# First attention of a two-layer model in passes over four neighbouring sequences, with projections ahead of numerators and one bias product for four output tiles

## The chip, the cores and the metric

The kernel runs on one core of a Trainium2 chip. The metric is the device time of one execution in microseconds, the median of several runs. One further execution was recorded by the hardware profiler; its rows are quoted below. TensorE (PE, with PEld for its weight loads) multiplies into PSUM, VectorE (DVE) and ScalarE (ACT) read PSUM and work on SBUF, GpSimd (POOL) issues indirect transfers, SyncE (SP) the others. Each engine executes its own list in program order and waits for semaphores.

## The reference

Two layers of attention and a mixture of experts over 8 sequences of 1024 tokens of width 128. The change touches the first attention alone, and the routing of the first mixture that runs beside it. What is computed there, for each sequence (the row normalisations ahead of attention and mixture and the residual additions are part of the model):

```python
q, k, v = proj(Wq, bq), proj(Wk, bk), proj(Wv, bv)      # 16 heads of 8
q_kern, k_kern = _kernel_exp(q), _kernel_exp(k)         # exp(x - max over the head)
kv = jnp.einsum('bhsd,bhse->bhde', k_kern, v)
k_sum = jnp.sum(k_kern, axis=2)
denom = jnp.einsum('bhqd,bhd->bhq', q_kern, k_sum) + 1e-06
y = jnp.einsum('bhqd,bhde->bhqe', q_kern, kv) / denom[..., None]
return y.transpose(0, 2, 1, 3).reshape(b, s, e) @ Wo.T + bo
...
gate_scores = jax.nn.softmax(jnp.einsum('btd,ed->bte', x, Wg), axis=-1)
topk_val, topk_idx = jax.lax.top_k(gate_scores, TOP_K)  # 2 of 8 experts
```

## The kernel before

The program has four stages, one after the other: the first attention with the routing of its rows to experts, the first mixture, the second attention, the second mixture. In the first stage a sequence is eight tiles of 128 tokens. The order on every engine is the order in which its function is written; semaphores named a0_... join the engines.

A pass, body(i, back, front) in each engine's function, finishes sequence i (back) and starts sequence f = i + 1 (front). In words:

- VectorE computes statistics of the rows, an inverse square root by an integer estimate and three iterations (rsqrt, 12 short dependent steps), and the normalised rows xn. TensorE transposes them (L1260 in transposes), ScalarE copies the transposes to xnT.
- TensorE projects a tile to queries, keys and values in one bank: a bias product (L1265, three rows of ones against three rows of bias) and the product itself (L1266), both in biased. The eight tiles are called P0 to P7 below. Two banks alternate, so P2 waits until VectorE has subtracted the maximum of P0 (less_maximum, L904 and L906) and ScalarE has copied its values.
- ScalarE takes exponentials of four tiles at a time, TensorE sums keys times values over the tiles (L1384) and transposes the queries. VectorE masks the sum to kvm (L918, L919).
- In the next pass TensorE multiplies queries by kvm, numerators and denominators at once (L1346); VectorE divides (L843 to L849) into y; TensorE transposes y and multiplies by the output matrix, one bias product for each tile (L1265, L1266); VectorE adds to the residual X (L865), takes statistics and roots and writes the normalised rows xn2 (L885).
- TensorE transposes xn2 and computes the gate logits (L1365). VectorE works through routing, in whose steps the maxima of the next sequence stand at the calls beside(k); TensorE's routing_sums count rows ahead of each (L1273 to L1280). The result is the index tile idx (L384), and GpSimd scatters the sequence's rows with 16 indirect transfers (L597).

There is one buffer xn2 and one idx for a sequence, so VectorE waits for a sequence's scatters before it writes the next xn2. Passes 1 to 6 are a loop on each engine.

## Time and profile before

| | us |
|---|---|
| median of 3 runs (lowest, highest) | 1781.63 (1774.25, 1799.1) |
| the profiled execution | 1770.11 |
| its span in the trace | 1768.3 |
| first attention, to the last write of idx | 404.2 |

### The profile page before, as it was taken

Reading aid. Unit: us, or ns where it says so; the run is one execution under the profiler, and the core shown is the slowest. Engines: PE = TensorE matmul, PEld = TensorE weight load, DVE = VectorE, ACT = ScalarE, POOL = GpSimd, SP = SyncE. Lnnn points to the kernel's source line nnn. Section 1 sums busy time; section 2 is a strip of 40 time slices with the busy share of each in tenths; the row PEclk is TensorE's granted clock in tenths of the full one; section 3 lists DMA queues with packets and bytes.
Section 4 is the critical chain, followed back from the end, with each engine's and each line's share of the span. In section 5 each row is a group of like instructions: output and inputs, shape, how many; then the busy total and the mean of one; then the engine's idle time right before and its main releaser. Section 6 shows DMA issues by size and latency. Waiting matters only on the chain.

```text
span 1768.3 us, 41337 instructions
## 1 busy us (share of the span) xinstructions
PE 1430.8 (81%) x13840; PEld 1094.7 (62%) x13840; DVE 1031.9 (58%) x3827; ACT 736.7 (42%) x2207; POOL 711.5 (40%) x768
## 2 busy tenths in 40 slices
PE   5777777772998884688788878788876799999998
PEld 2444445542877773455555555555565799999997
DVE  4556555552554444888888888888744222222258
ACT  1112111110222222667666666676643344444443
POOL 1033333333665553112344444444447055555510
PEclk9556565565999997799999999999987899999999
DMA  4000000003555552010111111111005577777766
GB/s 128 2 24 24 24 24 24 24 24 91 165 163 147 147 144 66 5 25 22 26 39 38 34 40 35 37 39 35 25 23 162 170 217 226 227 228 225 225 194 178
DMA packets 151514, 163.46 MB, mean 92 GB/s; under 512 B 20019, under 2 KB 122299, under 8 KB 151378
## 3 DMA queue, kind: packets, MB, share of 16 engines
q1 hardware_dynamic: 133970, 127.79, 26.1%
q0 software_dynamic: 17408, 33.87, 5.5%
q8 instruction: 84, 1.38, 0.3%
q14 instruction: 52, 0.43, 0.1%
HBM read 116.96 MB, written 46.70 MB: 93 GB/s over the span
## 4 chain that ended last, share of the span: by engine, by line
PE 40%; issue 23%; POOL 16%; ACT 8%; DVE 6%; POOLq 4%; DVEq 2%; DMA 1%; SPq 0%
PE bank L1266 11%; POOL ys L609 8%; ACT score L727 7%; POOL xs L597 4%; PE bank L1421 4%; PE bank L1401 4%; PE bank L1451 3%; PE bank L1415 3%; POOLq L214 3%; PE bank L1265 3%; POOL xs L633 2%; PE bank L1260 2%; PE bank L1314 2%; PE bank L1303 2%; PE bank L1365 1%
## 5 line engine op out<-in xcount | busy, mean ns | idle before, releaser
L1303 PE MATMUL bank<-XC,WT 128*128 128x256 f32 x1408 | 342.6, 387 | 20.1 <-DVE XC L964 20.1
L609 POOL DMA_INDIRECT ys<-YT,spot x288 | 285.0, 990 | 92.9 <-issue 92.9
L1303 PEld LDWEIGHTS bank<-XC,WT 128*128 128x128 f32 x1408 | 258.1, 193 | 55.3 <-DVE XC L964 26.6
L625 POOL TENSOR_SCALAR_AFFINE_SELECT score<-score 128x2048 f32<-128x2048 f32 x64 | 140.0, 2187 | 367.6 <-ACT score L727 367.6
L664 ACT ACTIVATE HT<-bank,WT 128x256 f32<-128x256 f32 x416 | 174.4, 470 | 232.2 <-PE bank L1303 229.6
L932 DVE TENSOR_TENSOR YT<-bank,BT 128x256 f32<-128x256 f32 x176 | 74.5, 424 | 321.5 <-DMA ys<-YT,spot 192.1
L1314 PEld LDWEIGHTS bank<-WT,HT 128*128 128x128 f32 x1664 | 202.6, 192 | 5.5
L1314 PE MATMUL bank<-WT,HT 128*128 128x128 f32 x1664 | 202.9, 275 | 0.0
L217 POOL TENSOR_TENSOR word<-word 1x1 f32<-1x1 f32 x152 | 27.9, 183 | 429.0 <-DVE idx L384 254.0
L1266 PE MATMUL bank<-WA,xnT 128*128 128x384 f32 x256 | 167.7, 748 | 0.1
L662 ACT ACTIVATE SG<-bank,WT 128x256 f32<-128x256 f32 x144 | 60.4, 471 | 218.4 <-PE bank L1303 218.4
L633 POOL DMA_INDIRECT xs<-xn,idx x128 | 127.8, 998 | 47.8 <-issue 30.9
L597 POOL DMA_INDIRECT xs<-xn,idx x128 | 124.8, 975 | 37.9 <-issue 37.9
L727 ACT ACTIVATE score<-bank 128x512 f32<-128x512 f32 x256 | 132.2, 603 | 17.6 <-PE bank L1401 17.6
L1291 PE MATMUL bank<-K,XT 128*128 128x128 f32 x352 | 71.6, 286 | 59.0 <-DMA XT<-xs 58.3
L1467 PE MATMUL bank<-K,xn 128*128 128x128 f32 x64 | 20.2, 316 | 115.0 <-ACT score L727 97.8
L1265 PEld LDWEIGHTS bank<-brow,ones 3*128 3x128 bf16 x256 | 24.0, 94 | 126.0 <-issue 68.0
L1260 PE MATMUL bank<-K,xn 128*128 128x128 f32 x128 | 33.1, 429 | 80.6 <-DVE xn L885 60.7
L673 ACT ACTIVATE qT<-bank 128x512 f32<-128x512 f32 x48 | 28.6, 597 | 163.4 <-PE bank L1260 163.2
L964 DVE COPY XC<-bank 128x256 f32<-128x256 f32 x176 | 73.4, 418 | 36.9 <-PE bank L1291 35.3
L956 DVE SCALAR_TENSOR_TENSOR HT<-bank,WT,SG 128x256 f32<-128x256 f32 x144 | 62.9, 479 | 54.7 <-ACT SG L662 54.6
L1265 PE MATMUL bank<-brow,ones 3*128 3x384 bf16 (+2 forms) x256 | 81.7, 319 | 15.2 <-ACT xnT L698 11.1
(222 smaller groups left out, 2772.2 us busy)
## 6 DMA issues: line engine op xcount, KB each, us to landing
WT<-w_exp SPq DMA_DIRECT2D x88, 514.5 KB, 3.8
XT<-xs SPq DMA_DIRECT2D x144, 130.0 KB, 2.8
WT<-w_exp SPq DMA_DIRECT2D x72, 258.5 KB, 2.7
got<-ys SPq DMA_DIRECT2D x64, 128.0 KB, 2.8
BT<-b_out SPq DMA_DIRECT2D x89, 64.0 KB, 4.1
ys<-YT,spot POOLq DMA_INDIRECT x288
X<-x_in SPq DMA_DIRECT2D x8, 512.0 KB, 4.1
xs<-xn,idx POOLq DMA_INDIRECT x256, 2.3
```

The lines of the kernel that those rows point to most:

```text
L597: g.indirect_dma_start(xs[n], bass.IndirectOffsetOnAxis(idx[:, t, c:c + 1], 0), xn2[:, t, 0:XW], None).then_inc(s(f"a{n}_scat"), 16)
L609: g.indirect_dma_start(ys[n], bass.IndirectOffsetOnAxis(spot[m][:, a_:a_ + 1], 0), YT[u][:, a_, :], None, bounds_check=2 * TOKENS - 1, oob ...
L625: g.affine_select(out=all_scores, in_=all_scores, compare_op=ALU.is_ge, fill=0.0, base=0, pattern=[[0, H], [1, P]], channel_multiplier=-1)\
L633: g.indirect_dma_start(xs[1], bass.IndirectOffsetOnAxis(idx[:, slot(i, t), c:c + 1], 0), xn2[:, slot(i, t), 0:XW], None).then_inc(s(f"a1_s ...
L664: last_ = a.activation(HT[u][:, cc, :], hp[:, c, :], ACT.Gelu_apprx_tanh, bias=bias)
L727: last = a.activation(score[:, t % 2, g, :, :].rearrange("p h c -> p (h c)"), banks[g][:, :], ACT.Square, scale=1.0 / DH)
L932: v.tensor_tensor(YT[u][:, :, :], banks[6 + u][:, 0:ROWS].rearrange("p (a d) -> p a d", d=D), bt[:, :].unsqueeze(1).broadcast_to([P, ROWS ...
L964: v.tensor_copy(XC[u], banks[u][:, 0:ROWS]).then_inc(s(f"b{n}_cols{u}"), 1)
L1265: pe.matmul(dst, ones3[:, :], brow[:, col:col + n], start=True, stop=False)
L1266: return pe.matmul(dst, lhsT, rhs, start=False, stop=True)
L1303: last = pe.matmul(hp[:, c, :], WT[m][:, P * cc:P * (cc + 1)], XC[u], start=True, stop=True)
L1314: last = pe.matmul(banks[6 + u][:, D * a_:D * (a_ + 1)], HT[u][:, c, P * a_:P * (a_ + 1)], rhs, start=(c == 0), stop=(c == chunks - 1))
```

## The change

The pass now covers four neighbouring sequences, body(i, norm, project, attend, route): normalise sequence i + 2, project i + 1, attend i, route i - 1. There are eleven passes, i from -2 to 8, written out without a loop. xn2, idx and the scatter semaphores have two turns. Banks are laid anew: projections in 0 and 1, every transpose in 2 and 3, numerators in 4 to 7 (gate logits and counts in the unused columns of 6, keys times values in those of 7), output halves in 4 and 5. An output half has one bias product of 512 columns, the bias row read four times, and then four products that add to it. The steps of the root (root(k)) and the additions and statistics stand beside the routing steps in beside(k).

```diff
-        def each_pair(eng, body):
-
-
-            body(-1, False, True)
-            body(0, True, True)
-            with eng.Fori(1, SEQS - 1) as i:
-                body(i, True, True)
-            body(SEQS - 1, True, False)
+            return [(s(f"a0_scat{u}"), 16 * T) for u in range(2)] if n == 0 else [(s(f"a1_scat{t}"), 32) for t in tiles]
+
+        def passes(body):
+
+            for i in range(-2, SEQS + 1):
+                body(i, i + 2 < SEQS, 0 <= i + 1 < SEQS, 0 <= i < SEQS, 0 <= i - 1 < SEQS)
...
-            v.tensor_copy(xn2[:, 0:T, D + 1], lr[:, 3, :])
+            v.tensor_copy(xn2[:, turn:turn + T, D + 1], lr[:, 3, :])
...
-            v.tensor_tensor(pos, banks[7][:, 256:256 + T * E].rearrange("p (t e) -> p t e", e=E),
+            v.tensor_tensor(pos, banks[6][:, 352:352 + T * E].rearrange("p (t e) -> p t e", e=E),
...
-            for signal, count in scattered(0):
-                wait_earlier(v, signal, count * i)
-            v.tensor_copy(idx[:, 0:T, 0], lr[:, 4, :])
-            v.tensor_copy(idx[:, 0:T, 1], lr[:, 5, :]).then_inc(idx_ready, 1)
+            v.tensor_copy(idx[:, turn:turn + T, 0], lr[:, 4, :])
+            v.tensor_copy(idx[:, turn:turn + T, 1], lr[:, 5, :]).then_inc(idx_ready, 1)
...
+            def scatter(i):
+                g.wait_ge(s("a0_idx"), i + 1)
...
+                if project:
+                    for half in range(2):
+                        evac(half, xnT, s("a0_t1"), f, s("a0_xT"))
+                value(0)
+                value(1)
+                if route:
+                    for half in range(2):
+                        evac(half, qT, s("a0_t4"), i - 1, s("a0_x2T"))
+                evac_y(0)
+                if route:
+                    a.wait_ge(s("a0_dmax"), i)
                     a.activation(lg[:, 0], lg[:, 4], ACT.Exp).then_inc(s("a0_p"), 1)
...
+                value(2)
+                evac_y(1)
+                value(3)
+                powers(0)
+                value(4)
+                evac_q(0)
+                for t in range(5, T):
+                    value(t)
+                powers(1)
+                evac_q(1)
+            passes(body)
...
+                def early():
+                    if project:
+                        less_maximum(0)
+                        less_maximum(2)
+                        v.drain()
+                        less_maximum(1)
+                        less_maximum(3)
+                    if attend:
+                        denominators(0)
+                    v.drain()
+                    if not attend:
+                        return
+                    invert(0)
+                    denominators(1)
+                    v.drain()
+                    quotients(0)
+                    invert(1)
+                    v.drain()
+                    quotients(1)
+
+                def beside(k):
+                    if project and k in maxima:
+                        less_maximum(maxima[k])
+                    if attend and k in attention:
+                        attention[k]()
+                    if norm and k == 2:
+                        stats1()
+                    if norm and k == 3:
+                        moments_of(0)
+                    if (norm or attend) and k >= 11:
+                        root(k - 11)
+
+                maxima = {0: 4, 1: 5, 3: 6, 4: 7, 6: 8, 7: 9, 9: 10, 10: 11, 11: 12, 12: 13, 13: 14, 14: 15}
+                attention = {5: lambda: add_attention(0), 6: lambda: stats2(0), 8: lambda: add_attention(1),
+                             9: lambda: stats2(1), 10: lambda: moments_of(T)}
+
...
+                early()
+                v.drain()
+                if route:
+                    routing(v, i - 1, banks[6][:, 288:288 + T * E].rearrange("p (t e) -> p t e", e=E), beside)
                 else:
                     for k in range(2 * T):
...
+                        beside(k)
                         v.drain()
...
                 v.drain()
...
+                for k in range(5, 12):
+                    if norm or attend:
+                        root(k)
+                        v.drain()
...
+                if attend:
+                    turn = T * (i % 2)
+                    if i >= 2:
+                        v.wait_ge(s(f"a0_scat{i % 2}"), 32 * T * (i // 2))
+                    v.tensor_copy(xn2[:, turn:turn + T, 0], K[:, C_TOKEN + T * i:C_TOKEN + T * i + T])
+                    for t in tiles:
+                        last = v.tensor_scalar(xn2[:, turn + t, 1:D + 1], X[:, T * i + t, :], mv[:, T + t, 0:1],
+                                               rs[:, 0, T + t:T + t + 1], ALU.subtract, ALU.mult)
+                        if t % 4 == 3:
+                            last.then_inc(s("a0_ln2"), 1)
+                v.drain()
+            passes(body)
...
+            def body(i, norm, project, attend, route):
                 f = i + 1
...
+
+                def project_tile(t):
+                    if not project:
+                        return
+                    if t == 0:
+                        pe.wait_ge(s("a0_xT"), 2 * f + 1)
+                    elif t == 4:
+                        pe.wait_ge(s("a0_xT"), 2 * f + 2)
                     if t >= 2:
                         pe.wait_ge(s("a0_qsub"), T * f + t - 1)
                         pe.wait_ge(s("a0_v"), T * f + t - 1)
...
+                    biased(banks[t % 2][:, 0:3 * D], xnT[:, P * t:P * (t + 1)], WA[0][:, 0:3 * D],
                            R_QKV0, 3 * D).then_inc(s("a0_qkv"), 1)
...
+
...
+                def output(half):
+                    if not attend:
+                        return
+                    pe.wait_ge(s("a0_yT"), 2 * i + half + 1)
+                    pe.matmul(banks[4 + half][:, :].rearrange("p (t d) -> p t d", d=D), ones3[:, :],
+                              brow[:, R_O0:R_O0 + D].unsqueeze(1).broadcast_to([3, 4, D]),
+                              start=True, stop=False, skip_group_check=True)
+                    for t in range(4):
+                        k = 4 * half + t
+                        last = pe.matmul(banks[4 + half][:, D * t:D * (t + 1)], qT[:, P * k:P * (k + 1)],
+                                         WA[0][:, 3 * D:4 * D], start=False, stop=(t == 3), skip_group_check=True)
+                    last.then_inc(s("a0_o"), 1)
+
+                def keys_values(half):
+                    if not project:
+                        return
                     pe.wait_ge(s("a0_exp"), 2 * f + half + 1)
                     pe.wait_ge(s("a0_v"), T * f + 4 * half + 4)
                     for t in range(4 * half, 4 * half + 4):
...
+                        last = pe.matmul(banks[7][:, 288:288 + D + 1], qk[:, t, D:2 * D], val[:, t, :],
+                                         start=(t == 0), stop=(t == T - 1), skip_group_check=True)
                     if half == 1:
                         last.then_inc(s("a0_kv"), 1)
...
+                    if attend:
+                        pe.wait_ge(s("a0_yT"), 2 * i + half + 1)
+                    else:
+                        pe.wait_ge(s("a0_xT"), 2 * f + half + 1)
+                    transposes(lambda t: qk[:, t, 0:D], half, s("a0_t2"))
+
+                def flip_rows(half):
+                    if not project:
+                        return
+                    if f > 0:
+                        pe.wait_ge(s("a0_qT"), 2 * i + half + 1)
+                    pe.wait_ge(s("a0_ln1"), 2 * f + half + 1)
+                    transposes(lambda t: xn[:, t, :], half, s("a0_t1"))
+
+                def numerators():
+                    if not attend:
+                        return
+                    pe.wait_ge(s("a0_kvm"), i + 1)
+                    pe.wait_ge(s("a0_qT"), 2 * i + 2)
+                    for c in range(4):
+                        for t in range(2):
+                            last = pe.matmul(banks[4 + c][:, (D + H) * t:(D + H) * (t + 1)],
+                                             qT[:, P * (2 * c + t):P * (2 * c + t + 1)], kvm[:, :],
+                                             start=True, stop=True, skip_group_check=True)
+                        last.then_inc(s("a0_num"), 1)
+
...
+                def gates():
+                    if not route:
+                        return
+                    if attend:
+                        pe.wait_ge(s("a0_y"), (T // 2) * i + 3)
+                    for t in tiles:
+                        if t % 4 == 0:
+                            pe.wait_ge(s("a0_x2T"), 2 * (i - 1) + t // 4 + 1)
+                        last = pe.matmul(banks[6][:, 288 + E * t:288 + E * (t + 1)], qT[:, P * t:P * (t + 1)],
+                                         WG[0][:, :], start=True, stop=True, skip_group_check=True)
+                    last.then_inc(s("a0_gate"), 1)
+
+                flip_rows(0)
+                flip_rows(1)
+                project_tile(0)
+                project_tile(1)
+                numerators()
+                flip_x2()
+                project_tile(2)
+                gates()
+                flip_y(0)
+                project_tile(3)
+                flip_y(1)
+                output(0)
+                project_tile(4)
+                output(1)
+                keys_values(0)
+                project_tile(5)
+                if route:
+                    routing_sums(banks[6], 352, s("a0_mask"), i - 1, s("a0_pre"))
+                project_tile(6)
+                project_tile(7)
+                keys_values(1)
+            passes(body)
```

Removed lines are shown at the start only; the functions before are printed above. Left out of the cut: flip_y and flip_x2, which transpose y and xn2 by halves as flip_rows does xn, the unchanged steps of routing, and functions that hold the former lines of VectorE under new names.

TensorE, the turn inside a pass from the last output tile through the transposes of xn2 and xn to P1, before (K holds the identity that transposes, WG0 is the gate matrix, brow the bias rows; ISA and REGISTER_ALU rows are bookkeeping of the loop):

```order
L1266 MATMUL bank3<-WA0,qT 128x128
L1260 MATMUL bank0<-K,xn2 128x128 x4
L1260 MATMUL bank1<-K,xn2 128x128 x4
L1258 ISA
L1260 MATMUL bank5<-K,xn 128x128 x4
L1258 REGISTER_ALU
L1260 MATMUL bank6<-K,xn 128x128 x4
L1365 MATMUL bank7<-WG0,qT 128x8 x8
L1265 MATMUL bank2<-brow,ones3 128x384
L1266 MATMUL bank2<-WA0,xnT 128x384
L1265 MATMUL bank3<-brow,ones3 128x384
L1266 MATMUL bank3<-WA0,xnT 128x384
```

The same engine at the head of a pass now, from the transposes of xn through P0 and P1:

```order
L1306 MATMUL bank2<-K,xn 128x128 x4
L1306 MATMUL bank3<-K,xn 128x128 x4
L1311 MATMUL bank0<-brow,ones3 128x384
L1312 MATMUL bank0<-WA0,xnT 128x384
L1311 MATMUL bank1<-brow,ones3 128x384
L1312 MATMUL bank1<-WA0,xnT 128x384
L1449 MATMUL bank4<-kvm,qT 128x144 x2
L1449 MATMUL bank5<-kvm,qT 128x144 x2
L1449 MATMUL bank6<-kvm,qT 128x144 x2
L1449 MATMUL bank7<-kvm,qT 128x144 x2
L1306 MATMUL bank2<-K,xn2 128x128 x4
L1306 MATMUL bank3<-K,xn2 128x128 x4
```

The transposes of xn2 and the gates no longer stand in front of P0; P0, P1 and the numerators stand ahead of them.

TensorE at the output products before, the middle four of the eight tiles, two of each half:

```order
L1265 MATMUL bank2<-brow,ones3 128x128
L1266 MATMUL bank2<-WA0,qT 128x128
L1265 MATMUL bank2<-brow,ones3 128x128
L1266 MATMUL bank2<-WA0,qT 128x128
L1265 MATMUL bank3<-brow,ones3 128x128
L1266 MATMUL bank3<-WA0,qT 128x128
L1265 MATMUL bank3<-brow,ones3 128x128
L1266 MATMUL bank3<-WA0,qT 128x128
```

And now, from the second half of the y transposes:

```order
L1306 MATMUL bank3<-K,y 128x128 x4
L1409 MATMUL bank4<-brow,ones3 128x512
L1414 MATMUL bank4<-WA0,qT 128x128 x4
L1311 MATMUL bank0<-brow,ones3 128x384
L1312 MATMUL bank0<-WA0,xnT 128x384
L1409 MATMUL bank5<-brow,ones3 128x512
L1414 MATMUL bank5<-WA0,qT 128x128 x4
L1424 MATMUL bank7<-val,qk 128x129 x4
L1306 MATMUL bank2<-K,qk 128x128 x4
```

Eight bias products of 128 columns became two of 512, and P4 stands between the halves.

VectorE at the turn of a pass before, from the last maximum through kvm to the first quotients:

```order
L904 TENSOR_REDUCE mx<-bank3 128x32
L906 TENSOR_TENSOR qk<-bank3,mx 128x256
L918 TENSOR_TENSOR kvm<-bank4,K 128x128
L919 TENSOR_SCALAR kvm<-K,bank4 128x16
L306 UNCONDITIONAL_BRANCH
L306 ISA
L843 TENSOR_SCALAR den<-bank5 128x32
L842 REGISTER_ALU
L843 TENSOR_SCALAR den<-bank6 128x32
L846 RECIPROCAL den<-den 128x64
L849 TENSOR_TENSOR y<-bank5,den 128x256
```

VectorE at the turn now, from the normalisation of xn through xn2 and kvm (L937, L938) to the first denominators:

```order
L955 TENSOR_SCALAR xn<-X,mv,rs 128x128 x8
L963 COPY xn2<-K 128x8
L965 TENSOR_SCALAR xn2<-X,mv,rs 128x128 x8
L937 TENSOR_TENSOR kvm<-bank7,K 128x128
L938 TENSOR_SCALAR kvm<-K,bank7 128x16
L893 TENSOR_REDUCE mx<-bank0 128x32
L893 TENSOR_REDUCE mx<-bank1 128x32
L895 TENSOR_TENSOR qk<-bank0,mx 128x256
L895 TENSOR_TENSOR qk<-bank1,mx 128x256
L838 TENSOR_SCALAR den<-bank4 128x32
L838 TENSOR_SCALAR den<-bank5 128x32
L842 RECIPROCAL den<-den 128x64
```

The first four maximum steps moved between kvm and the denominators, and both normalisations moved ahead of kvm.

## Rows read from the trace of the kernel before

**Rows 1.** The page, part 2: granted clock in tenths, 40 slices of 44.2 us

```profile
PEclk9556565565999997799999999999987899999999
```

**Rows 2.** One pass: us; busy (instructions) of PE, PEld, DVE, ACT, POOL; clock; DMA

```profile
90.00:136.50 46.50, 37.33 (x151) 22.70 (x151) 26.82 (x119) 8.84 (x19) 15.43 (x17) 0.60 0.07 24
```

**Rows 3.** Tile idx: ns min/median/max of one, first and last start

```profile
L384 DVE CAST idx<-lr x8: 165/166/168, 85.2 to 404.2; 128x8 int32<-128x8 f32 x8
```

**Rows 4.** Waits from 0 to 430 us: total us, times, longest

```profile
PE bank L1260 <- DVE xn L885: 60.7, 8, 8.7
DVE lr L322 <- PE bank L1365: 33.4, 8, 4.4
```

**Rows 5.** Timeline of TensorE at the low clock: start, us, operation, count

```profile
50.78 0.28 PE L1265 MATMUL bank<-brow,ones 3*128 3x128 bf16 x1
...
51.72 0.28 PE L1265 MATMUL bank<-brow,ones 3*128 3x128 bf16 x1
...
108.71 4.19 PE L1260 MATMUL bank<-K,xn 128*128 128x128 f32 x16 [7.38 <-DVE xn L885]
...
112.69 3.42 PE L1365 MATMUL bank<-WG,qT 128*128 128x8 f32 x16
...
118.05 0.50 PE L1265 MATMUL bank<-brow,ones 3*128 3x384 bf16 x1
...
120.06 0.50 PE L1265 MATMUL bank<-brow,ones 3*128 3x384 bf16 x1
...
132.59 1.93 PE L1384 MATMUL bank<-val,qk 128*128 128x129 f32 x8
```

**Rows 6.** Timeline of TensorE at the high clock, and the routing sums

```profile
135.15 1.16 PE L1384 MATMUL bank<-val,qk 128*128 128x129 f32 x8
...
136.14 0.60 PE L1260 MATMUL bank<-K,qk 128*128 128x128 f32 x4
...
136.94 2.22 PE L1346 MATMUL bank<-kvm,qT 128*128 128x144 f32 x16 [0.20 <-DVE kvm L919]
...
159.11 1.85 PE L1365 MATMUL bank<-WG,qT 128*128 128x8 f32 x16
160.89 0.33 PE L1265 MATMUL bank<-brow,ones 3*128 3x384 bf16 x1
...
162.00 0.50 PE L1265 MATMUL bank<-brow,ones 3*128 3x384 bf16 x1
...
171.90 0.40 PE L1273 MATMUL bank<-mask,prefix 128*128 128x8 bf16 x8
...
172.67 0.50 PE L1265 MATMUL bank<-brow,ones 3*128 3x384 bf16 x1
```

**Rows 7.** Short stretches, TensorE alone: us, busy us (instructions), clock, DMA

```profile
96.00:98.00 2.00, 2.00 (x10) 0.79 0.19 65
118.00:120.00 2.00, 2.00 (x4) 0.50 0.00 0
134.00:136.00 2.00, 1.97 (x14) 0.82 0.20 67
158.00:159.00 1.00, 1.00 (x7) 0.70 0.00 0
162.00:163.00 1.00, 1.00 (x3) 0.51 0.00 0
```

**Rows 8.** Timeline of VectorE: two root steps and the normalisation

```profile
105.55 0.18 DVE L202 SCALAR_TENSOR_TENSOR rs<-rs 128x16 f32<-128x16 f32 x1
105.80 0.18 DVE L204 TENSOR_TENSOR rs<-rs 128x16 f32<-128x16 f32 x1
...
107.54 2.13 DVE L885 TENSOR_SCALAR xn<-X,mv,rs 128x128 f32 x8
```

**Rows 9.** Timeline of VectorE: the first and the last kvm

```profile
42.41 0.23 DVE L919 TENSOR_SCALAR kvm<-K,bank 128x16 f32<-128x16 f32 x1
...
372.80 0.27 DVE L919 TENSOR_SCALAR kvm<-K,bank 128x16 f32<-128x16 f32 x1
```

269 lines of the change are left out of this document (101 added, 168 removed), and 4 rows, old and new, of the table S.

## The prediction

> **What bounds the kernel now.** I read the slices of the page first. The granted TensorE clock is near its upper level of 2.4 GHz in most slices, and the first ten slices, about 442 us, are the ones where it is mostly at the lower level of 1.2 GHz [rows 1]. They are the first attention, the only stage that the diff touches, so everything below is about it. The row of the index tile dates the stage: the last write of idx comes at 404.2 and the first at 85.2, so seven sequences take 319.0 us, 45.6 us each [rows 3]. GpSimd's scatters of a sequence follow each write.
>
> Next the stretch view: in the pass from 90.0 to 136.5 TensorE is busy for 37.33 us, VectorE for 26.82, ScalarE for 8.84, GpSimd with the scatters for 15.43, at a clock of 0.60 [rows 2]. GpSimd is no bound, nor would it be in a pass of 30 us, and its scatters behind the last idx stay as they are. Nobody is busy throughout; the waits say why. TensorE waits in front of the transposes of the normalised rows 60.7 us in 8 waits, 7.6 each (VectorE adds the output, takes statistics and roots and normalises), and VectorE waits 33.4 us in 8, 4.2 each, for the gate logits [rows 4]. The two engines take turns, and TensorE works mostly at the low clock. Both are attacked by the change: the work of four neighbouring sequences is laid side by side.
>
> **TensorE's work of one pass, term by term.** At the low clock [rows 5]: a projection tile recurs after 2.01 us (118.05 to 120.06), eight make 16.1; 16 transposes take 4.19, the 32 of a pass 8.4; the gate logits 3.42; keys times values 1.93 per half, 3.9. The numerators are not shown at this clock; priced like keys times values by their columns (1.93/8 x 144/129 = 0.27) the 16 instructions give 4.3. An output tile with its own bias product recurs after 0.94 us (50.78 to 51.72), eight make 7.5. After the change a half has one bias product of 512 columns and four products in a row. The trace has no such bias product; by its 384-column row (0.50 [rows 5]) I estimate 0.67, no less than the 0.28 of the 128-column form. For four products in a row the nearest row is keys times values (1.93), so an output half costs 2.6 and both 5.2. The bias edit alone saves 2.3 us of TensorE time in a pass at this clock. The routing sums take 0.77 (171.90 to 172.67 [rows 6]). Sum after: 16.1 + 8.4 + 3.4 + 3.9 + 4.3 + 5.2 + 0.8 = **42.1 us**.
>
> At the high clock [rows 6]: projection tile 1.11 (160.89 to 162.00), eight 8.9; four transposes 0.60, 32 make 4.8; gates 1.85; keys times values 2.3; numerators 2.22; outputs 2 x (0.44 + 1.16) = 3.2, the bias again by its 384-column row (0.33); sums 0.8. Total **24.1 us**.
>
> **VectorE's work of one pass** hardly changes: the 26.82 us of [rows 2], and between two dependent steps 0.07 us (a root step of 0.18 recurs after 0.25 [rows 8]). About 30 such gaps remain in the new order, 2.1 us. VectorE therefore needs about 29 us, with no wait.
>
> So a pass lies between 29 us (VectorE, if TensorE runs high) and 42 us plus waits (TensorE, if low), against 45.6 now. **The clock decides**.
>
> **Which part will run high?** In [rows 5, 7] the clock stays at 0.50 for projections, one after the other, though TensorE has no gap there: 118 to 120 is busy for 2.00 of 2.00 us at 0.50. It rises each time soon after keys times values begins (132.59, and the window from 134 has 0.82) and once in the transposes ahead of the gates (158 to 159: 0.70). It falls during output products with a bias each (96 to 98: 0.79) and once behind the gates and one projection tile (162 to 163: 0.51). What ran while it rose was transposes and products without small bias products between them. In the new order such work is spread through the pass: eight row transposes lead it, numerators and eight more transposes stand together, the output halves and keys times values follow each other, and at most two projection tiles stand in a row except near the end. I expect rises at numerators and at keys times values, and a fall behind the gates. That leaves low: half of the numerators (2.1), P0 and P1 (4.0), both transposes of y (2.1), P3 and P4 (4.0), the outputs (5.2); together 17.4 of 42.1 us. So about 0.6 of the work, in low-clock terms, runs high: 42.1 - 0.6 x (42.1 - 24.1) = 31.3 us.
>
> A rule of the Trainium skill bears on this: TensorE: Matmul & The Clock Gate, section "HAM oscillation — how this bites in real kernels", says that idle gaps let the clock fall and that a kernel keeps it high by leaving none. The projections of [rows 5, 7] speak against it as a sufficient condition: no gap, and 0.50. By the rule the new pass, nearly without gaps, would run high from end to end; its time is that of the second rival below.
>
> **Waits in the new pass.** VectorE's last step, a root chain of seven steps (1.8 us) and two normalisations of eight (2.13 each [rows 8]), stands between the last maximum and the next kvm. Over it TensorE has the second half of keys times values, four transposes of queries and eight of rows; the exponential ahead of them and the copy behind are not covered. I take 2 us, bounded by nothing and by the 6.1 us of the whole step. The quotients, which the gates now wait for, lie under the row transposes, P2 and the numerators' tail. The second xn2 buffer takes the wait for the scatters away: two passes cover 15.43 us of GpSimd [rows 2]. Pass: **33 us**.
>
> **The sum** against the profiled execution (1770.11 us; span 1768.3 and 1.8 around it). First kvm: 42.41 now [rows 9]; the first half of keys times values with its transposes goes between P4 and P5 (1.93 + 1.05) and the normalisation of the next rows stands ahead (2.13 and part of the roots): 48. Pass 0 has no gates, no transposes of xn2 and no sums: 42.1 - 6.3 = 35.8 low, 24.1 - 3.9 = 20.2 high, mixed 26.4, with the 2 us 28. Passes 1 to 5: 5 x 33 = 165. Pass 6 has no statistics and normalisation of another sequence: 29. The end: from the last kvm to the last idx 31.4 us now (372.80 to 404.2 [rows 3, 9]), with the routing of sequence 6 folded between its steps, about 37. Together 307 instead of 404.2: **97 us less**, 1673 in the profiled execution. That execution lies 11.5 us below the median of the runs, which I take as the base: 1781.6 - 97 = **1685 us**. What follows the last idx keeps its instructions and I count it at nothing.
>
> **Rivals.**
> Partly low: the rises come only at keys times values, as now, so 0.25 of the work runs high. Pass 42.1 - 4.5 + 2 = 39.6; 48 + 33 + 198 + 36 + 38 = 353, 51 us less, 1731. For it: each rise but one in the trace is there. Against: numerators and transposes are of the same kind, and now stand together.
>
> High throughout: TensorE's 24.1 us lie under VectorE's 29, and with 1 us of waits a pass is 30: 48 + 26 + 150 + 27 + 35 = 286, 118 us less, 1664. Against it stands 0.50 in the gapless projections, and the gates, behind which the clock once fell. This is where the rule of the Trainium skill on the gate above would put it.
>
> Low throughout: 42.1 + 2.3 = 44.4 a pass; 48 + 38 + 222 + 42 + 40 = 390, 14 us less, 1768. No change that can be told: within 2% of 1781.6 (35.6 us), about what a measurement of this kernel can resolve. It would need the numerators and transposes not to raise the clock at all.
>
> Slower: two queues in program order hold each other up. VectorE's list has the quotients ahead of maximum 4 and the gates' maximum ahead of it too; TensorE's has P2, the gates and the y transposes in a row. If, at the low clock, VectorE's last step (6.1) lies open to TensorE and the wait for the gates keeps its present 4.2 [rows 4], a pass is 42.1 + 10 = 52 us, and 48 + 7 x 52 - 9 + 40 = 443, 39 us more, 1820. The break-even is a pass of 46.5 us, slower by 2% begins at 51.6. Against it: TensorE has row transposes, P0 and P1 over the last step.
>
> **How the numbers follow.** Forecast, 0.55 to 0.75 of the work high: 0.68. High throughout 0.12, partly low 0.10, low throughout 0.07, slower 0.03. Forecast, high and partly low are all faster by over 2%: 0.90; same 0.07; slower 0.03. The range runs from a little below the high rival to a little above the partly low one, 1660 to 1736; what it leaves out is the low and the slow case, 0.10, and some spread at either end.
>
> **What would show it.** The last idx at about 307; seven writes of idx some 33 us apart; a granted clock between 0.7 and 0.9 in the stage, with rises near the numerators (L1449) and near L1424 and falls near L1474 or in the output products; four output tiles behind one bias product at 1.2 to 2 us; TensorE's wait for the normalised rows below 3 us instead of 7.6; VectorE busy for over eight tenths. A clock of 0.5 throughout, waits of TensorE for y or of VectorE for L1474 above 4 us a pass, or a wait of POOL or xn2 for scatters would prove the steps wrong.

## The result, and the profile after

The changed kernel took 1663.18 us (median of 4 runs, 1659.49 to 1691.66), the kernel before 1780.84 beside it; the ratio is 0.9317, 95% interval 0.9231 to 0.9404. Faster, as forecast, and more so than the forecast's 1685. One of the four runs, 1691.66, was disturbed and is not in the ratio; disturbed too was the profiled execution (1716.0) of the run below that moves the normalisation xn alone to ScalarE. On another chip, later, the same two gave 1672.93 and 1771.74, ratio 0.946 (0.9392 to 0.9529).

The slices of the changed kernel's page, 41.6 us each. In the first six, up to 249 us, the granted clock is at eight tenths and more, where [rows 1] show five and six from the second slice on; in the seventh, with the end of the stage, it is at five:

```profile
PEclk9898895599999769899999999999879899999999
```

The row of idx (answers to [rows 3]), with the scatters that follow it and the row of kvm [rows 9]; first and last start stand behind the durations:

```profile
L573 POOL DMA_INDIRECT xs<-xn,idx x128: 952/958/1332, 102.0 to 318.6; - x128
...
L360 DVE CAST idx<-lr x8: 165/166/167, 101.5 to 292.4; 128x8 int32<-128x8 f32 x8
```

```profile
L937 DVE TENSOR_TENSOR kvm<-bank,K x8: 291/292/292, 47.6 to 256.2; 128x128 f32<-128x128 f32 x8
```

The last idx comes at 292.4 instead of 404.2, 111.8 us earlier. The last scatter comes at 318.6 instead of 424.8, 106.2 earlier: sequence 7's idx follows that of sequence 6 after 15.6 us (276.8 to 292.4), sooner than GpSimd is done with the sixteen scatters before, so the scatters behind the last idx take 26.2 us instead of 20.6. The span falls by 106.1 (1768.3 to 1662.2): everything behind the last scatter takes 1343.6, and took 1343.5. So in these two executions the whole gain lies in the first attention; that the rest agrees to 0.1 us is partly luck, since it took from 1328 to 1362 in other runs (see the end).

One steady pass, from kvm to kvm (answers to [rows 2]; TensorE, weight loads, VectorE, ScalarE, GpSimd, clock):

```profile
138.30:169.00 30.70, 25.06 (x147) 17.14 (x145) 24.94 (x120) 8.70 (x19) 15.78 (x17) 0.89 0.11 36
```

VectorE has nearly its old busy time (24.94 after 26.82), TensorE 12 us less by the clock and the bias products, and the pass is 30.7; in the kernel before, passes 1 to 5 took 46.9 on the mean, kvm to kvm. The waits up to the last scatter (total, times, longest; answers to [rows 4]):

```profile
PE bank L1424 <- ACT qk L660: 33.3, 15, 3.4
DVE mx L893 <- PE bank L1312: 22.6, 18, 4.6
PE bank L1306 <- DVE xn L955: 20.4, 2, 20.2
DVE lr L300 <- PE bank L1474: 17.0, 8, 4.5
```

TensorE's wait for the normalised rows is left once, with 20.2 of the 20.4 us, ahead of the first pass; VectorE's wait for the gates is halved. New is TensorE's wait for the exponentials, 3.4 us ahead of the second half of keys times values. The timeline of TensorE at that turn, where one pass goes over into the next:

```profile
158.66 0.32 PE L1311 MATMUL bank<-brow,ones 3*128 3x384 bf16 x1 [0.17 <-ACT val L655]
158.91 0.91 PE L1312 MATMUL bank<-WA,xnT 128*128 128x384 f32 x2
163.16 2.09 PE L1424 MATMUL bank<-val,qk 128*128 128x129 f32 x8 [3.35 <-ACT qk L660]
165.04 1.06 PE L1306 MATMUL bank<-K,qk 128*128 128x128 f32 x4
165.90 2.01 PE L1306 MATMUL bank<-K,xn 128*128 128x128 f32 x8
167.84 0.50 PE L1311 MATMUL bank<-brow,ones 3*128 3x384 bf16 x1
...
169.25 0.33 PE L1311 MATMUL bank<-brow,ones 3*128 3x384 bf16 x1
169.52 0.91 PE L1312 MATMUL bank<-WA,xnT 128*128 128x384 f32 x2
170.26 2.12 PE L1449 MATMUL bank<-kvm,qT 128*128 128x144 f32 x16
172.22 1.04 PE L1306 MATMUL bank<-K,xn 128*128 128x128 f32 x8
```

Keys times values takes 2.09 for eight products and the row transposes 2.01, the low clock's times; ahead of the wait and from 168.6 on the times are the high clock's. Stretches of the same kernel, TensorE alone (us; busy; clock), the last one from pass 1:

```profile
144.00:152.00 8.00, 7.90 (x48) 1.00 0.16 50
152.00:160.00 8.00, 5.70 (x44) 1.00 0.03 8
162.00:168.00 6.00, 4.84 (x21) 0.50 0.16 50
169.00:175.00 6.00, 5.84 (x37) 1.00 0.16 56
...
87.00:90.00 3.00, 3.00 (x10) 0.50 0.01 3
```

The first of these holds the gates and an output half, where I had forecast a fall. In passes 2 to 5 the clock falls once, in the wait for the second exponential, and rises 6.8 us later, after 5.4 us of TensorE work without a gap. So 24 of 30.7 us run high. Pass 1 is different: there the clock falls twice for some 3 us each, at the turn and, with TensorE busy throughout, from 86.7 on just behind the gates, as forecast. VectorE at the turn of the timeline above:

```profile
164.37 2.23 DVE L955 TENSOR_SCALAR xn<-X,mv,rs 128x128 f32<-128x128 f32 x8
...
166.53 2.17 DVE L965 TENSOR_SCALAR xn<-X,mv,rs 128x128 f32<-128x128 f32 x8
168.79 0.29 DVE L937 TENSOR_TENSOR kvm<-bank,K 128x128 f32<-128x128 f32 x1
169.00 0.23 DVE L938 TENSOR_SCALAR kvm<-K,bank 128x16 f32<-128x16 f32 x1
169.36 0.42 DVE L893 TENSOR_REDUCE mx<-bank 128x32 f32<-128x256 f32 x1
170.47 0.42 DVE L893 TENSOR_REDUCE mx<-bank 128x32 f32<-128x256 f32 x1 [0.68 <-PE bank L1312]
```

VectorE works from the last maximum into the first one of the next pass and waits only 0.68, for P1. Elsewhere in a pass it waits 1.71 for the gates and 0.41 for an exponential (both near 146).

**Theory A** from these rows: VectorE's list with its small gaps sets the pass of 30.2 us (mean of passes 1 to 5), and TensorE, mostly at the high clock, keeps step, at the turn by a hair. **Rivals**: TensorE's chain and its clock still set it (C); the wide bias product keeps the clock up (B).

### The profile page after: what moved, and what is told of

Same layout as the page of the kernel before. It is cut to its first block, busy times and chain, and to the rows that moved or that the text cites. A ratio compares the mean times of both kernels' runs of the same rounds, so it can differ in the third digit from the quotient of the medians.

```text
span 1662.2 us, 40836 instructions
## 1 busy us (share of the span) xinstructions
PE 1360.0 (82%) x13792; PEld 1071.7 (64%) x13792; DVE 1020.1 (61%) x3824; ACT 734.2 (44%) x2207; POOL 707.0 (43%) x760
## 3 DMA queue, kind: packets, MB, share of 16 engines
q1 hardware_dynamic: 133970, 127.79, 28.3%
## 4 chain that ended last, share of the span: by engine, by line
PE 31%; issue 25%; POOL 17%; DVE 10%; ACT 9%; POOLq 4%; DVEq 3%; DMA 1%; SPq 0%
POOL ys L585 10%; ACT score L724 7%; PE bank L1312 6%; PE bank L1531 4%; PE bank L1525 4%; PE bank L1511 4%; PE bank L1561 3%; POOLq L199 3%; POOL xs L608 2%; POOL xs L573 2%; PE bank L1311 2%; PE bank L1306 1%; POOL word L202 1%; PE bank L1543 1%; DVE X L1060 1%
## 5 line engine op out<-in xcount | busy, mean ns | idle before, releaser
L608 POOL DMA_INDIRECT xs<-xn,idx x128 | 126.4, 988 | 47.2 <-issue 30.9
L724 ACT ACTIVATE score<-bank 128x512 f32<-128x512 f32 x256 | 132.2, 603 | 17.4 <-PE bank L1511 17.4
L1312 PE MATMUL bank<-WA,xnT 128*128 128x384 f32 x256 | 129.5, 590 | 0.0
L1577 PE MATMUL bank<-K,xn 128*128 128x128 f32 x64 | 20.0, 313 | 114.8 <-ACT score L724 98.0
L1577 PEld LDWEIGHTS bank<-K,xn 128*128 128x128 f32 x64 | 9.1, 142 | 129.7 <-issue 108.8
L1075 DVE SCALAR_TENSOR_TENSOR recs<-recs 128x2 f32<-128x2 f32 x73 | 88.7, 1215 | 0.9
L1525 PE MATMUL bank<-score,vpad 128*32 128x128 f32 x2048 | 86.8, 322 | 0.3 <-DVE X L1183 0.3
L1337 PEld LDWEIGHTS bank<-K,XT 128*128 128x128 f32 x352 | 42.5, 144 | 67.2 <-DMA XT<-xs 64.1
```

The source lines that it names most:

```text
L608: g.indirect_dma_start(xs[1], bass.IndirectOffsetOnAxis(idx[:, slot(i, t), c:c + 1], 0), xn2[:, slot(i, t), 0:XW], None).then_inc(s(f"a1_s ...
L724: last = a.activation(score[:, t % 2, g, :, :].rearrange("p h c -> p (h c)"), banks[g][:, :], ACT.Square, scale=1.0 / DH)
L1075: v.scalar_tensor_tensor(e2, e1, -0.5 / scale, r, ALU.mult, ALU.mult)
L1312: return pe.matmul(dst, lhsT, rhs, start=False, stop=True)
L1337: last = pe.transpose(banks[u][:, P * a_:P * (a_ + 1)], XT[m][:, a_, 1:D + 1], ident)
L1525: last = pe.matmul(banks[6][32 * g:32 * g + 32, 0:P], vpad[:, t, g, 32 * hh:32 * hh + 32], score[:, t % 2, g, hh, :], start=(hh == 0), sto ...
```

## The experiments

Each was profiled beside the kernel before. Since the stages behind the first attention vary from run to run (see the end), I compare the last idx and the passes of the profiled executions first, and then the medians. Passes are from kvm to kvm; "last idx" is the start of its last write. The kernel before itself ranged over 25 to 36 us beside them, so a ratio to it says less than the passes do.

### Small bias products again

```diff
-                    pe.matmul(banks[4 + half]..., ones3, brow broadcast to 4 tiles, start=True, stop=False)
                     for t in range(4):
-                        last = pe.matmul(..., start=False, stop=(t == 3))
+                        last = biased(banks[4 + half][:, D * t:D * (t + 1)], qT[:, P * k:P * (k + 1)], ..., D)
```

> The changed kernel with the output halves as they were: a bias product for each of the four tiles. In the changed kernel's trace an output half takes 1.46 us (147.99 to 149.45); with eight small products at the high clock the trace of before shows 1.15 us for two tiles (378.35 to 379.50), so 2.3 a half and 1.7 more a pass. Theory A, that VectorE's own list sets the pass of 30.2 us: TensorE waits 5.6 us a pass, the longer halves go into that, passes stay 30 to 31, last idx 292 to 297, time 1664 to 1670. Rival B, that the wide bias product is what keeps the granted clock at 1.0 through the output halves (my forecast had them at 0.5): the clock falls there, passes grow to 33 or 34, last idx 308 to 315, time 1680 to 1687.

> The changed kernel with a bias product for each tile of an output half once more. Theory A and O: 1 to 5 us above the changed kernel beside it, passes of 30.3 to 31. Rival B, the wide product keeps the clock up in most executions: median 15 to 25 us above the changed kernel, and where the profiled execution is one of these, passes of 33 to 35 with the clock at 0.5 in the output halves or for more than one turn's length.

Last idx 296.7 both times, passes 1 to 5 of 30.6 on the mean, and the clock stays up through the output halves, as with the wide product. Stretch and timeline of the first run's profile, TensorE alone:

```profile
139.50:163.20 23.70, 20.71 (x130) 1.00 0.10 32
```

```profile
149.15 0.23 PE L1311 MATMUL bank<-brow,ones 3*128 3x128 bf16 x1
...
151.45 0.33 PE L1311 MATMUL bank<-brow,ones 3*128 3x384 bf16 x1
```

A half takes 2.3 us (149.15 to 151.45) at 1.00. B falls for the clock: in the profiled executions the wide product is worth 4 us in the stage. The medians say 1682.83 and 1686.26, the latter 13 above the changed kernel beside it where A said 1 to 5, and all six of these times lie above that kernel's six. The second profile has 23 us more than the first (last scatter 322.7 both times, span 1684.9 against 1662.0) behind the first attention, in code that is the same. Whether that is chance or follows from the edit stays open.

### The bias product alone, in the kernel before

```diff
                         for t in range(4):
-                            last = biased(banks[2 + half][:, D * t:D * (t + 1)], ..., R_O0, D)
+                            last = pe.matmul(banks[2 + half][:, D * t:D * (t + 1)], ..., start=False, stop=(t == 3))
```

with the one bias product of 512 columns ahead of the loop.

> The kernel before with one part of the change alone: one bias product for the four tiles of an output half. At the low clock the trace of before shows 0.94 us from tile to tile in an output half (99.59 to 100.53), 3.8 a half; the changed kernel's half at the low clock, from its early passes, is worth some 2.5 (an estimate, 1.46 at the high clock times the 3.8 to 2.3 of the small products). Theory A: both halves stand on the path from the quotients to the residual, so a pass loses up to 2.5 us and the last idx comes at 385 to 390 instead of 404, ratio 0.989 to 0.992. Rival H, the products are hidden: 402 to 406, ratio 1. Rival B, the wide product also keeps the granted clock up: 5 us a pass or more, last idx 360 to 375.

Last idx 385.7, passes of 43.6 to 44.4 but for one of 47.1; ratio 0.9826 (0.9748 to 0.9904), not clear of 2%. Theory A in the stage, as expected, with passes 2.6 us shorter on the mean of all seven. A half at the low clock in that trace:

```profile
138.70 0.60 PE L1353 MATMUL bank<-brow,ones 3*128 3x512 bf16 x1
139.24 2.08 PE L1358 MATMUL bank<-WA,qT 128*128 128x128 f32 x8
141.25 0.60 PE L1353 MATMUL bank<-brow,ones 3*128 3x512 bf16 x1
```

2.55 us. The same edit is worth 18.5 us of stage where TensorE is waited for and 4 where VectorE sets the pass.

### Passes written out, in the kernel before

```diff
-            body(0, True, True)
-            with eng.Fori(1, SEQS - 1) as i:
+            for i in range(SEQS - 1):
                 body(i, True, True)
```

GpSimd's loop over the sequences, which scatters their rows, is written out in the same way.

> The kernel before with its passes written out in place of the loop on each engine, nothing else. Theory A: nothing, last idx 402 to 406, ratio 1 within its interval. Rival: the loop's turn costs each engine a stretch at the pass boundary, 0.5 to 1 us a pass, last idx 397 to 401.

Last idx 405.4, nothing gained in the stage; the median was 1792.07, ratio 1.0085 (1.004 to 1.013), and the profiled execution (1769.17) doesn't show from where. The loop's removal gives no part of the gain.

### One turn of xn2

```diff
-                    if i >= 2:
-                        v.wait_ge(s(f"a0_scat{i % 2}"), 32 * T * (i // 2))
+                    turn = 0
+                    if i >= 1:
+                        v.wait_ge(s(f"a0_scat{(i - 1) % 2}"), 32 * T * ((i + 1) // 2))
```

idx has one turn as well.

> The changed kernel with one turn of xn2 and idx in place of two, so that VectorE waits at the end of a pass for the scatters of the sequence before. In the changed kernel idx comes 23 us into a pass (138.09 to 161.28) and the sixteen scatters take 20.6 us, the last of them some 2.4 more to land (median of the profile's row): xn2 can begin at 46 and the next kvm at 48 to 49. Theory K, the second turn is what lets the pass fall below the scatters' chain: passes of 47 to 50, as in the kernel before, last idx 395 to 430, time 1760 to 1795, ratio near 1. Rival L, the scatters are mostly done and the wait is short: 33 to 38, last idx 310 to 340, time 1685 to 1715.

Passes 1 to 5 of 47.2 to 49.7, last idx 416.5, ratio 1.0111 (1.002 to 1.0201). VectorE's longest wait in that trace (total, times, longest):

```profile
DVE xn L963 <- DMA xs<-xn,idx: 123.2, 7, 19.5
```

K. Without the second buffers the whole change is worth nothing: each pass then holds a routing and the scatters behind it, one after the other. That chain was as long as the pass already in the kernel before, where idx came at 85.2, VectorE began xn2 at 107.5 (its scatters had landed) and the next idx came at 132.2: 47.0 us. VectorE's waits for scatters, in the kernel before and then with the bias product alone (L217 is the step behind that wait):

```profile
DVE word L217 <- DMA xs<-xn,idx: 4.1, 4, 1.6
...
DVE word L217 <- DMA xs<-xn,idx: 9.7, 7, 2.9
```

In the kernel before, the scatters were the last to be waited for in four of seven passes, by at most 1.6 us; with 2.5 us taken off TensorE they were it in all seven. The second buffers in the old order, without the rest of the change, were not run; these 4.1 us don't suggest that they alone would gain much. The new layout of the banks was not run by itself either.

### Numerators ahead of P0 and P1

```diff
                 flip_rows(1)
+                numerators()
                 project_tile(0)
                 project_tile(1)
-                numerators()
```

and on VectorE the quotients ahead of the first maxima.

> The changed kernel with the numerators ahead of P0 and P1 on TensorE and the quotients ahead of the first maxima on VectorE, so one of the change's three named parts undone. Theory A: kvm comes after VectorE's whole tail, TensorE stands idle for it with its row transposes done, P0 begins 2.1 us later (sixteen products 2.12 at 170.26) and the first maxima wait for it behind the quotients; 1.5 to 3 us a pass, last idx 303 to 315, time 1675 to 1687. Rival F, the order is worth nothing since VectorE has the quotients to do in the meantime: last idx 291 to 296, time 1663 to 1668.

Last idx 314.0, passes 33.0 to 36.1, 4.5 us longer on the mean where A said 1.5 to 3; ratio 0.9558 (0.9473 to 0.9644). TensorE waits for kvm and then once more, and the clock stays low through the numerators (3.92 instead of 2.12); the timeline:

```profile
143.55 2.01 PE L1304 MATMUL bank<-K,xn 128*128 128x128 f32 x8
146.52 3.92 PE L1447 MATMUL bank<-kvm,qT 128*128 128x144 f32 x16 [0.96 <-DVE kvm L936]
```

The two orders together, TensorE's and VectorE's, are worth 22 us of the stage. A said nothing of the clock: the numerators alone lose 1.8 us a pass by it, and in this pass it falls again at the end of the gates (0.50 from 157 to 163).

### More work on VectorE

The loop of the eight normalisations of xn2 stands twice.

> The changed kernel with VectorE's eight normalisations of xn2 written twice, with the same result: 2.17 us more VectorE work in each pass that attends, behind xn and ahead of kvm. Theory A, VectorE's list sets the pass: 8 passes grow by 2.1 each, last idx 292 + 15 to 17 = 307 to 309, time 1678 to 1682. Rival C, the granted clock and TensorE's chain (exponentials, keys times values, transposes, P0) set it and VectorE only waits at the turn: 0 to 0.7 a pass, last idx 292 to 297, time 1664 to 1669.

Passes 1 to 5 of 31.5 to 32.4, 1.6 more on the mean for 2.17 more of work; last idx 305.4. Mostly A; the rest of the 2.17 came out of VectorE's waits for P0 and P1, which fell from 4.0 us in these five passes to 0.9. But of the 13.0 us by which the last idx comes later, 5.0 belong to pass 6 (31.8 instead of 26.8), in which the clock was low for longer, TensorE busy throughout:

```profile
244.00:253.00 9.00, 9.00 (x26) 0.50 0.09 30
```

### TensorE kept busy through part of its wait

```diff
                 project_tile(7)
+                if project and attend:
+                    for k in range(12):
+                        pe.transpose(banks[4][:, P * (k % 4):P * (k % 4 + 1)], ident, ident)
                 keys_values(1)
```

> The changed kernel with twelve transposes of the identity behind P7 in passes that project and attend, into bank 4, which nobody reads any more: they fill most of the 3.35 us in which TensorE waits for the second exponential, after which the granted clock is 0.5 for 6.8 us in every steady pass. Theory A with D, that this idle time is what lowers the clock: the clock stays at 1.0 at the turn, keys times values takes 1.2 instead of 2.09 and the row transposes 1.0 instead of 2.01, but VectorE's tail (roots, xn, xn2, kvm) is as long as before, so a pass gains the 0.68 us that VectorE waits for P1 and no more: last idx 287 to 292, time 1659 to 1664. Rival C, TensorE's clock sets the pass: 2 to 3 us less a pass, last idx 272 to 280, time 1644 to 1652. Rival E, the clock falls for another reason: it still falls once a pass, last idx 292 to 297.

Passes 1 to 5 took 29.6, 29.5, 29.6, then 32.8 and 31.8; last idx 290.4; ratio 0.935 (0.9273 to 0.9427). The first three gained 0.6, about what VectorE had waited for P1: A. C is out. The transposes took some 1.4 us of the wait (from 154.77) and left 2.04. In the fourth pass the clock was low at the start, from 159.2 to 169.4. It also fell at the end of the gates or just behind, as I had forecast, in three passes (at 111.4, 142.1 and 203.6); the first two of these falls cost nothing that the passes show (29.5 and 29.6), the third lasted to 213.8 in the fifth pass. Two stretches of that trace, TensorE alone:

```profile
136.00:142.00 6.00, 5.85 (x41) 1.00 0.17 56
...
142.20:145.50 3.30, 3.30 (x13) 0.50 0.13 40
```

### Normalisations on ScalarE, and a mere delay there

xn by eight activations with scale and offset, behind the second exponential; then xn2 too; then, in the changed kernel unaltered otherwise, eight copies that nobody reads in the same place:

```diff
                 powers(1)
+                if project and attend:
+                    for k in range(8):
+                        a.activation(spare[:, k, :], X[:, 0:4, :]..., ACT.Copy)
                 evac_q(1)
```

> The changed kernel with the eight normalisations of xn on ScalarE (scale and offset from one short VectorE step), behind the second exponential and ahead of the copy of the second query transposes. VectorE's tail at the turn is 2.0 us shorter (2.23 less a step of 0.2), ScalarE gets eight of some 0.28. Theory A, the turn is balanced between VectorE's tail and TensorE's chain at the low clock: TensorE's chain now ends last, a pass gains 0 to 0.7 us where the clock falls at the turn and up to 2 where it does not, last idx 284 to 293, time 1656 to 1665. Rival G, VectorE's list alone sets the pass: 2.0 a pass, last idx 276 to 280, time 1646 to 1652. Rival I, ScalarE's eight delay the copy that TensorE waits for: 1 to 2 us a pass more, last idx 300 to 306.

> As the run before, and the eight normalisations of xn2 on ScalarE too, in the next pass behind the copies of the row transposes. VectorE's list is 4.1 us shorter a pass than in the changed kernel. Theory A: TensorE's chain sets the pass, the further 2.1 us bring nothing: last idx within 2 us of the run with xn alone, time 1654 to 1665. Rival G, VectorE's list alone sets the pass: another 2 us a pass, last idx 262 to 268, time 1632 to 1640. GpSimd needs 20.6 us for a sequence's sixteen scatters, below every pass here, so it decides only behind the last idx.

> The changed kernel with eight copies of 128x512 on ScalarE behind the second exponential, read by nobody, in passes that project and attend: VectorE's work and TensorE's are as in the changed kernel, only the copy of the second query transposes comes some 0.9 us later (from 166.1 to about 167), as it did with the normalisation on ScalarE. Theory M, that the pass of 34.2 us there came from this delay through the granted clock (0.84 us of TensorE waiting between the halves of the row transposes, then 13.6 us at 0.5 instead of 6.8): passes of 33 to 35, last idx 308 to 320, time 1680 to 1692. Rival N, the delay costs its own length and the rest came of the moved work itself: 31 to 31.5, last idx 297 to 302, time 1668 to 1674.

All three: passes 1 to 5 of 34.1 to 34.4 on the mean, last idx 316.6, 317.5 and 313.7; ratios 0.9519, 0.9535, 0.9543. Four microseconds of VectorE's work less made the pass 4 us longer, and the delay alone does the same, so M. The delayed copy is ScalarE's L648. TensorE in the trace with the delay:

```profile
173.98 2.09 PE L1428 MATMUL bank<-val,qk 128*128 128x129 f32 x8 [3.35 <-ACT qk L661]
...
178.62 1.12 PE L1310 MATMUL bank<-K,xn 128*128 128x128 f32 x4 [0.84 <-ACT qT L648]
...
180.09 1.65 PE L1316 MATMUL bank<-WA,xnT 128*128 128x384 f32 x2
...
183.54 3.34 PE L1453 MATMUL bank<-kvm,qT 128*128 128x144 f32 x16
```

and its stretches:

```profile
172.00:186.00 14.00, 11.18 (x37) 0.51 0.16 50
186.00:206.00 20.00, 16.46 (x110) 1.00 0.06 21
```

A second wait of 0.84 us at the turn, and the clock is low for 13.7 us instead of 6.8, through P0, P1 and most of the numerators; with both normalisations moved, VectorE is done early and waits 5.4 us for P0. I had put the delay (rival I) at its own length.

### Statistics into the gates' wait

```diff
-                    if norm and k == 2:
-                        stats1()
...
                 early()
+                if norm:
+                    stats1()
```

> The changed kernel with VectorE's eight statistics of sequence i + 2 (1.64 us) ahead of the gates' maximum, where VectorE waits 1.71 us for the gates in each pass, and no longer in the middle of routing. Theory A, VectorE's list with its waits sets the pass: everything behind comes 1.6 us earlier, passes 28.5 to 29, last idx 281 to 285, time 1652 to 1656. Rival C, TensorE's chain sets it: 30.2 as before. Rival J, TensorE's idle time shifts and the granted clock falls for longer than 6.8 us a pass, as with the normalisation on ScalarE: passes of 32 to 35, last idx 300 to 320, time 1672 to 1692.

> The changed kernel itself, unaltered, another profiled execution on the chip of the next three. Theory O, the mostly high clock belongs to the change: passes 1 to 5 of 30 to 31, the clock at 0.5 for about 6.8 us at each turn, last idx 288 to 297, times 1655 to 1668 in nearly all executions. Rival P, it is one of several patterns that executions fall into: some executions with passes of 33 to 35, times spread over 20 us and more.

> The statistics of sequence i + 2 in the gates' wait once more, beside the changed kernel on the same chip. Theory A: 1.3 to 1.6 us a pass less, last idx 280 to 286, median 8 to 14 us below the changed kernel. Rival P: the difference is that of the patterns of the clock, medians within 5 us.

The first run: passes 28.3 to 29.8, mean 29.1, last idx 284.3, median 1649.65, ratio 0.934 (0.9248 to 0.9433). The wait for the gates is gone there:

```profile
169.84 1.64 DVE L863 BATCH_NORM_STATS2 stats<-X 128x6 f32<-128x128 f32 x8
171.64 0.22 DVE L300 TENSOR_REDUCE lr<-bank 128x8 f32<-128x64 f32 x1 [0.16 <-PE bank L1474]
```

On one chip with the changed kernel: 1655.07 against 1672.93 (0.9363, 0.9295 to 0.943, against 0.946, 0.9392 to 0.9529), last scatter 312.8 against 318.4. The intervals overlap a little. Last idx was earlier both times (284.3 and 286.8 against 292.4 twice). The first run bears out Theory A. The second does so only in part: its passes 1 to 5 took 30.8 on the mean against 30.5 beside it, three of them 31.4 to 32.2, two of these with 10 us more at the low clock, and its 5.6 us came from pass 0, pass 6 and the end. Of the 18 us between the medians the stage shows no more than that. The changed kernel showed the same passes as in its first profile (30.2 to 30.9, low for 6.8 us at each turn), so O for the passes. Its times spread over 21 us all the same, three of six above O's 1668, and one profile doesn't tell where.

### Two more on top

> Both together: the statistics ahead of the gates' maximum, and sixteen transposes of the identity behind P7, so that TensorE doesn't stand idle until the second exponential. Theory A with the clock's part as shown by the twelve transposes (29.6 where the clock stayed at 1.0): 28.0 a pass, last idx 268 to 278, time 1638 to 1648, below both kernels. Rival J, the clock falls elsewhere (behind the gates, as with twelve transposes at 142.1): some passes of 30 to 32, last idx 280 to 292, time 1650 to 1662.

> The statistics in the gates' wait, and the second exponential in two halves of two tiles, so that TensorE can take the keys and values and the query transposes of tiles 4 and 5 while VectorE still works at tile 7; its wait of 3.35 us becomes one of some 2 and one of 0.5. Theory A: VectorE's list sets the pass, the 1.3 us that it waits for P0 and P1 at the turn are what can go: 0.5 to 1.3 us a pass less than with the statistics alone, last idx 276 to 281. Rival M, two waits lower the clock for longer than one: passes of 30 to 34, last idx 290 to 312.

With sixteen transposes behind P7: passes of 28.2 to 28.8 where the clock stayed up at the turn, then one of 33.4; last idx 287.9, median 1658.2 (0.9421). With the second exponential halved: 30.7 to 31.9, last idx 296.2, median 1663.41 (0.9442). Neither beats the statistics alone; in both the clock falls in new places, as rivals J and M had it.

## Where the prediction was right, and the step that failed

The direction was right, and so was the claim that the clock decides. Which engine would set the pass was forecast wrongly, and so the size fell short: 0.9317 of 1781.6 us is 1659.9, just under the low end of the range.

- **What bounds the kernel**: right for the stage; all the gain is in the first attention. "GpSimd is no bound" holds for the new pass, but read from 15.43 us of busy time it missed the chain of idx, scatters and xn2, which was as long as a pass before (47.0 us, under "One turn of xn2").
- **The clock decides**: right, and it still does: 30 or 34 us a pass hang on waits of under 1 us.
- **The step that failed** is "about 0.6 of the work, in low-clock terms, runs high" with its list of low parts (half of the numerators, P0, P1, P3, P4, both transposes of y, the outputs) and "a fall behind the gates". Measured in passes 2 to 5: one fall a pass, in the wait for the second exponential. What I had counted as high there, the second half of keys times values and the row transposes, ran low, and of my list only part of P0 did. The fall behind the gates came in pass 1 alone. TensorE was busy for 25.06 us instead of 31.3, and so VectorE, not TensorE, sets the pass. So passes 1 to 5 took 151.0 us (78.47 to 229.44) instead of 165, 14 of the 14.6 by which the last idx came early. The rest cancels: first kvm 47.6 (48), pass 0 30.8 (28), pass 6 26.8 (29), end 36.2 (37).
- **The waits**: 2 us of TensorE's were added to its work, for the exponential above all. The wait is there, with 3.35 us, but in a pass that VectorE sets it lies beside VectorE's work; what counts is VectorE's own waits, 3.2 us in the pass shown (1.7 of them for the gates, which had no price).
- **The rule of the Trainium skill** (TensorE: Matmul & The Clock Gate, section "HAM oscillation — how this bites in real kernels"), that gaps lower the clock, is borne out where I set it aside: each fall in passes 2 to 5 lies in a gap, and one more gap of 0.84 us kept the clock low. My rows against it stand too, the projections at 0.50 without a gap. The experiments add two more: with twelve transposes the clock fell at 142.1, with TensorE busy for 5.85 of the 6 us before, and with more work on VectorE it stayed at 0.50 for 9 us with TensorE busy throughout. As the only condition, then, no; as the one to look for first, yes.
- **VectorE's floor**: 29 us estimated, some 1.5 too many. The shortest steady pass, 28.15 with the statistics moved and sixteen transposes, had VectorE busy for 24.96 and waiting for other engines for 0.6; the estimate had 26.82 of busy time. That 29.1 came with the gates' wait filled is no proof of it.
- **The bias product**: 2.6 a half estimated at the low clock, 2.55 measured; 1.6 at the high one, 1.40 measured (from 147.99 to the next product at 149.39).
- **"Scatters behind the last idx stay as they are"**: wrong by 5.6 us, the backlog of two idx 15.6 us apart. It took back part of the 14.6.
- **The second xn2 takes the wait away**: right, and without it there was no gain at all, though the forecast gave it no price.
- **The base**: 97 us were forecast and 106 came in the profiled executions, 118 between the medians. I subtracted from a median 11.5 above the profiled execution; the change's own profiled execution lies at its median. Of the 22 us between 1685 and 1663, 9 belong to the mechanism and the rest to this. On the second chip the ratio of 0.946 would have given 1685 with the same passes of 30 us: a right number would have been luck.
- **The rivals**: "high throughout" named the right time (1664) by 118 us less in the stage, of which 111.8 came, and it had VectorE set a pass of 30. Only the clock throughout is not what came: it is low for 6.8 us a pass, where VectorE's work covers it. "Slower" had a wait at the turn in mind, but for VectorE's last step; TensorE waits there for the exponential ahead of it.

## What to carry to other kernels

Once two engines are nearly balanced, look at the turn of the pass, where the chains meet: there a delay of 0.8 us cost 4 us through the clock, and work taken off the busiest engine made the kernel slower because it was put in that place. Moving work into a wait of the same engine (here statistics into the wait for the gates) was the further step with the earliest last idx and the lowest medians, though its steady passes were shorter in only one run of two. And ask of each buffer which chain it puts end to end, and add that chain up over engines: with one copy of xn2 and idx the new order gained nothing of its 106 us.

## What the runs showed of the hardware

- The granted clock answers to a shift in time, not only to the amount of work: the changed kernel's passes take 30 us with one low stretch of 6.8 us, and 34 with one of 13.7 when eight idle copies on ScalarE delay a copy for TensorE by about 1 us.
- From the last scatter to the end, in code that is the same, fifteen of the sixteen profiled runs of the experiments took 1328 to 1362 us, most of the spread ahead of the second attention's first scatter (438.5 to 466.5 from the last scatter of the first). A difference of 10 us in the first attention is seen in the trace and hardly in the times.
- An activation with scale and offset by row took 0.40 us for a 128x128 tile (3.19 for eight), where I had counted 0.28, the price of a copy.
